# One attention and expert kernel: the projections of a unit put into one run, and the rope at the head of the next unit

## The edit

- On TensorE both pairs of PV of unit n-1 come in one run, between the two rounds of scores. Behind the second round come values of n+1, queries of n+2 and keys of n+2 in one run. The spread and output projection of an ended batch stand between the scores and that run.
- On VectorE the rope of unit n+1 stands at the head of slot n, ahead of all four clips of unit n, with its four operations together (in some units a scale between the products and the sums).
- On ScalarE the copy of PV stands ahead of the third exponential, the copies of the values between the third and the fourth, and the copy of the queries behind the fourth.
- The queries' PSUM bank is now that of PV (4), and values have banks 6 and 7 to themselves; transposes in the units and two routing steps move to bank 4. Waits follow the new order. The number of matmuls, exponentials, clips and rope operations is the same.

```diff
-        PV_B, SUM_B, KEY_P, QUERY_B, VALUE_B = 4, 5, 3, 6, (7, 6)
-        FIRST_QUERY_B, FIRST_VALUE_B = 5, (2, 3)
-        TURN_B = (5, 5, 5, 7, 7)
+        PV_B, SUM_B, KEY_P, QUERY_B, VALUE_B = 4, 5, 3, 4, (6, 7)
+        FIRST_QUERY_B, FIRST_VALUE_B = (5, 4), (2, 3)
+        TURN_B = (4, 5, 5, 4, 4)
         SPREAD_B, SPREAD_LAST_B = (5, 5, 5, 5), (5, 2, 3, 5)
         COMB_B, UP_B, RESULT_B, TURNED_B = (1, 4), (6, 7), (0, 5), (2, 2, 3)
-        ROUTE_B = (7, 3)
+        ROUTE_B = (4, 3)
...
             def queries(n, to=QUERY_B):
                 b, g = divmod(n, G)
-                if n:
-                    pe.wait_ge(k_taken, n + 1)
+                if g == 0:
+                    pe.wait_ge(split_done, b + 1)
+                after(pe, pv_taken, n - 2)
...
             def values(n, half, to=VALUE_B):
                 b, g = divmod(n, G)
                 w = GH * DH
-                if half and n:
-                    pe.wait_ge(q_done, n + 1)
+                if n:
+                    pe.wait_ge(k_taken, n + 1)
                 for t in range(2):
...
-            def weigh(n, pair):
+            def weigh(n):
                 pe.wait_ge(v_done, 2 * n + 2)
-                pe.wait_ge(clip_done, 4 * n + 2 + pair + 1)
-                if pair == 0:
-                    after(pe, pv_taken, n)
-                for kt in range(KT):
-                    for odd in range(2):
-                        h = 2 * pair + odd
-                        ins = mm(bank(PV_B)[DH * odd:DH * odd + DH, pair * NQ:(pair + 1) * NQ],
-                                 v_sb[:, n % 2, kt, h * DH:(h + 1) * DH], e_at(n, kt // 2)[:, h, kt % 2, :],
-                                 start=(kt == 0), stop=(kt == KT - 1))
-                ins.then_inc(pv_done, 1)
+
+                pe.wait_ge(q_done, min(n + 3, UNITS))
+                if n == ROUTE_UNIT[3]:
+                    pe.wait_ge(logits_taken, 1)
+                if n == UNITS - 1:
+                    pe.wait_ge(combT_done, 1)
+                after(pe, pv_taken, n)
+                for pair in range(2):
+                    pe.wait_ge(clip_done, 4 * n + 2 + pair + 1)
+                    for kt in range(KT):
+                        for odd in range(2):
+                            h = 2 * pair + odd
+                            ins = mm(bank(PV_B)[DH * odd:DH * odd + DH, pair * NQ:(pair + 1) * NQ],
+                                     v_sb[:, n % 2, kt, h * DH:(h + 1) * DH], e_at(n, kt // 2)[:, h, kt % 2, :],
+                                     start=(kt == 0), stop=(kt == KT - 1))
+                    ins.then_inc(pv_done, 1)
...
 
             def slot(n):
                 b, s = divmod(n, G)
-                more = n + 1 < UNITS
                 if n == 0:
                     keys(1)
                 scores(n, 0)
-                if more and n:
-                    if n == ROUTE_UNIT[3]:
-                        pe.wait_ge(hT_done, 1)
-                    keys(n + 1)
-                if s == 2 and b:
-                    spread(b - 1, 2)
-                if s == 3 and b:
-                    project(b - 1)
+                if n == 0:
+                    queries(1, FIRST_QUERY_B[1])
                 if n:
-                    weigh(n - 1, 0)
+                    weigh(n - 1)
                 if s == 1 and b:
                     spread(b - 1, 0)
                 scores(n, 1)
-                for i in range(3, len(MORE)):
+
+                for i in range(len(MORE)):
                     if n == TURN_UNIT[i]:
                         turn_more(i)
                 if n in ROUTE_UNIT[2:]:
-                    pe.wait_ge(k_taken, n + 2)
+                    pe.wait_ge(pv_taken, n)
                     route(0, ROUTE_UNIT.index(n) - 2)
                 if n == UNITS - 1:
-                    pe.wait_ge(v_done, 2 * UNITS)
+                    pe.wait_ge(pv_taken, n)
                     route(0, 2)
-                if more:
-                    queries(n + 1)
-                if n:
-                    weigh(n - 1, 1)
-                if s == 1 and b:
-                    spread(b - 1, 1)
+                if s in (1, 2) and b:
+                    spread(b - 1, s)
+                if s == 3 and b:
+                    project(b - 1)
+                if n + 1 < UNITS:
+                    values(n + 1, 0)
+                    values(n + 1, 1)
+                if n + 2 < UNITS:
+                    if n == 0:
+                        pe.wait_ge(q_done, 2)
+                    for i in range(len(MORE)):
+                        if n == TURN_UNIT[i] and TURN_B[i] == PV_B:
+                            pe.wait_ge(affine, i + 1)
+                    if n == ROUTE_UNIT[2]:
+                        pe.wait_ge(hT_done, 1)
+                    queries(n + 2)
+                    keys(n + 2)
                 if s == 2 and b:
                     spread(b - 1, 3)
-                if more:
-                    if n + 1 == TURN_UNIT[3] + 1 or n + 1 == TURN_UNIT[4] + 1:
-                        pe.wait_ge(affine, TURN_UNIT.index(n) + 1)
-                    if n == ROUTE_UNIT[2]:
-                        pe.wait_ge(hT_done, 1)
-                    if n == ROUTE_UNIT[3]:
-                        pe.wait_ge(logits_taken, 1)
-                    values(n + 1, 0)
-                    values(n + 1, 1)
-                if n == 1:
-                    turn_more(0)
-                    turn_more(1)
-                if n == 2:
-                    turn_more(2)
                 if s == 3:
                     sums(n - 3)
                     sums(n - 2)
...
             def slot(n):
                 b, s = divmod(n, G)
-                more = n + 1 < UNITS
                 exps(n, 0, 0)
                 exps(n, 0, 1)
+                if n == 0:
+                    queries_out(1, FIRST_QUERY_B[1])
+                if n == UNITS - 2:
+                    route(0, 1)
                 if n in W_HI_UNIT:
                     w12_hi(W_HI_UNIT.index(n))
                 if n in SPLIT_UNIT:
                     act.wait_ge(affine, (2, 4, 5)[b])
                     latents_hi(b + 1)
                     context_hi(b + 1)
+                if n:
+                    take(n - 1)
                 exps(n, 1, 0)
+                for i in range(len(MORE)):
+                    if n == TURN_UNIT[i]:
+                        affine_more(i)
+                if n + 1 < UNITS:
+                    values_out(n + 1, 0)
+                    values_out(n + 1, 1)
                 exps(n, 1, 1)
-                if n == UNITS - 2:
-                    route(0, 1)
-                if n in TURN_UNIT[3:]:
-                    affine_more(TURN_UNIT.index(n))
+                if n + 2 < UNITS:
+                    queries_out(n + 2)
                 if n == UNITS - 1:
                     route(0, 2)
-                if more:
-                    queries_out(n + 1)
-                if n:
-                    take(n - 1)
-                if more:
-                    values_out(n + 1, 0)
-                    values_out(n + 1, 1)
-                if n == 1:
-                    affine_more(0)
-                    affine_more(1)
-                if n == 2:
-                    affine_more(2)
...
@@ -1040,38 +1034,39 @@
                 more = n + 1 < UNITS
                 if s == 1 and b:
                     reciprocals(b - 1)
-                if s == 2 and b:
-                    scale(b - 1, 1)
-                if n == 0:
-                    rotate_cos(1)
-                    rotate_sin(1)
-                    rotate_sum(1)
-                clip(n, 0, 0)
-                if more and n:
+                if more:
                     rotate_cos(n + 1)
-                clip(n, 0, 1)
-                if more and n:
                     rotate_sin(n + 1)
-                    rotate_sum(n + 1)
                 if s == 1 and b:
                     scale(b - 1, 0)
+                if more:
+                    rotate_sum(n + 1)
+                clip(n, 0, 0)
+                clip(n, 0, 1)
+                if n in SPLIT_UNIT:
+                    split(b + 1)
+                if n == 1:
+                    dve.wait_ge(rstd_done, 3)
+                    normalise_all([(x_rows[:, t, :], x_all[:, t, :], x_slot(t)) for t in range(QT, 3 * QT)], norm_more[1])
+                if n == ROUTE_UNIT[2]:
+                    route(0, "turned")
+                if n == ROUTE_UNIT[3]:
+                    route(0, "split")
+                if s in (1, 2) and b:
+                    scale(b - 1, s)
+                clip(n, 1, 0)
                 if s == 2 and b:
-                    scale(b - 1, 2)
+                    scale(b - 1, 3)
+                if n == ROUTE_UNIT[3]:
+                    route(0, "logits")
+                clip(n, 1, 1)
                 if s == 3 and b:
                     residual(b - 1)
-                if n in SPLIT_UNIT:
-                    split(b + 1)
-                clip(n, 1, 0)
-                clip(n, 1, 1)
```

(25 more changed lines are left out.)

## The computation

```python
lat = layer_norm(layernorm(x), g, b); ctx = layer_norm(ctx_1024, g, b)
q = heads(lat @ Wq); k, v = split(ctx @ Wkv); k = apply_rope(heads(k), cos, sin)
attn = softmax(clip(q @ k.T * 64**-0.5, -11, 11))
x = x + (attn @ v) @ Wo + bo
h = layernorm(x); logits = h @ router_w.T            # the top 2 of 8, softmax of the two
x = x + sum_e combine[e] * (gelu(h @ w1[e].T + b1[e]) @ w2[e].T + b2[e])
```

## Baseline

| | before |
|---|---|
| time, median of 3 runs (lowest to highest) | 311.75 us (310.86 to 312.51) |
| time of the profiled execution, and its span | 310.69 us, 308.9 us |
| busy: TensorE matmuls, weight loads | 286.0 us (93%), 209.0 us (68%) |
| busy: VectorE, ScalarE, GpSimd | 233.5 us (76%), 157.2 us (51%), 176.5 us (57%) |
| chain that ended last | TensorE 49%, VectorE 22%, issue 12%, GpSimd 5%, ScalarE 5% |
| score matmuls, 1024 | 64.3 us busy, first 17.7 us, last 232.4 us |
| granted TensorE clock | 0.999 |

### One profiled run, no edit

How to read it: one execution, slowest core, us unless ns; L and a number is a source line. 1 busy time by engine, 2 the same in 40 slices (tenths; PEclk the granted TensorE clock), 3 DMA queues, 4 the chain that set the end, 5 groups by cost and what they waited for, 6 DMA issues and landing times.

```text
span 308.9 us, 6268 instructions
## 1 busy us (share of the span) xinstructions
PE 286.0 (93%) x2522; PEld 209.0 (68%) x2522; DVE 233.5 (76%) x374; ACT 157.2 (51%) x224; POOL 176.5 (57%) x99
## 2 busy tenths in 40 slices
PE   5768988989999899999999999979899999989995
PEld 5657666756767587676768767657686587757773
DVE  5876969999897957499695759995886767863533
ACT  2655464464655353652554255243627362857762
POOL 2307997656556463756556375355554573867772
PEclk9999999999999999999999999999999999999999
DMA  7970000000003000000000000000000000000101
GB/s 212 346 223 1 2 0 2 3 0 2 2 0 120 18 3 0 3 11 0 2 3 0 2 0 2 2 0 2 1 2 2 0 0 0 4 0 0 36 0 34
DMA packets 7500, 8.05 MB, mean 26 GB/s; under 512 B 912, under 2 KB 6432, under 8 KB 7216
## 3 DMA queue, kind: packets, MB, share of 16 engines
q1 hardware_dynamic: 7472, 7.66, 8.0%
HBM read 7.13 MB, written 0.52 MB: 25 GB/s over the span
## 4 chain that ended last, share of the span: by engine, by line
PE 49%; DVE 22%; issue 12%; POOL 5%; ACT 5%; SPq 5%; DMA 1%; POOLq 0%; DVEq 0%; ACTq 0%
PE ps L433 11%; PE ps L446 9%; PE ps L379 6%; PE ps L381 4%; PE ps L380 4%; DVE e_buf L934 4%; PE ps L481 4%; DVE rope_s L921 3%; DVE k_rot L915 3%; ACT e_buf L730 3%; PE ps L460 2%; DVE cT_all L882 2%; SPq L357 2%; PE ps L637 2%; DVE recip L938 2%
## 5 line engine op out<-in xcount | busy, mean ns | idle before, releaser
L1199 POOL TENSOR_TENSOR half_sum<-e_buf 128x1024 f32<-128x1024 f32 x32 | 79.8, 2495 | 94.8 <-DVE e_buf L934 94.7
L730 ACT ACTIVATE e_buf<-ps 128x1024 f32<-128x1024 f32 x64 | 62.1, 1022 | 85.7 <-PE ps L433 85.7
L934 DVE TENSOR_SCALAR e_buf<-e_buf 128x1024 f32<-128x1024 f32 x64 | 49.0, 781 | 35.8 <-ACT e_buf L730 35.6
L433 PE MATMUL ps<-q_sb,k_rot 32*128 32x256 f32 x1024 | 64.3, 387 | 2.7 <-ACT e_buf L730 2.7
L446 PE MATMUL ps<-e_buf,v_sb 128*64 128x256 f32 x512 | 62.1, 385 | 0.0
L433 PEld LDWEIGHTS ps<-q_sb,k_rot 32*128 32x128 f32 x1024 | 49.3, 184 | 14.3 <-issue 7.8
L1247 POOL TENSOR_TENSOR w_split<-e_buf,w_split 128x512 fp32r<-128x512 f32 x31 | 40.0, 1298 | 17.1 <-ACT w_split L833 13.5
L446 PEld LDWEIGHTS ps<-e_buf,v_sb 128*64 128x64 f32 x512 | 34.0, 136 | 20.5 <-issue 3.8
L1204 POOL TENSOR_TENSOR key_sum<-half_sum 128x1024 f32<-128x1024 f32 x16 | 38.1, 2379 | 1.3
L1134 DVE TENSOR_TENSOR e_buf<-e_buf,ps 128x512 f32<-128x512 f32 x32 | 21.4, 684 | 18.0 <-ACT e_buf L827 15.3
L827 ACT ACTIVATE e_buf<-ps,b_sb 128x512 f32<-128x512 f32 x32 | 22.0, 687 | 12.6 <-PE ps L381 12.6
(11 more groups left out here) (118 smaller groups left out, 485.1 us busy)
## 6 DMA issues: line engine op xcount, KB each, us to landing
w_ffn_raw<-w_t SPq DMA_DIRECT2D x2, 1024.0 KB, 5.3
cT_all<-ctx_in SPq DMA_DIRECT2D x1, 768.0 KB, 8.4
e_buf<-wk SPq DMA_DIRECT2D x1, 512.0 KB, 4.3
e_buf<-wq SPq DMA_DIRECT2D x1, 512.0 KB, 5.2
e_buf<-wv SPq DMA_DIRECT2D x1, 512.0 KB, 6.4
o_sb<-consts SPq DMA_DIRECT2D x1, 512.0 KB
wo_sb<-wo SPq DMA_DIRECT2D x1, 512.0 KB
x_all<-x SPq DMA_DIRECT2D x1, 384.0 KB, 9.2
```

What stands on the lines that cost most here:

```text
L433: ins = mm(bank(h)[:, (kt % 2) * NQ:(kt % 2 + 1) * NQ], k_rot[rows, n % 2, half, kt * P:(kt + 1) * P], q_sb[rows, n % 2, half, :], start=( ...
L730: nc.scalar.activation(e_at(n, r)[:, 2 * i:2 * i + 2, :, :].rearrange("p h k q -> p (h k q)"), flat(ps[i][:, :, :]), ACT.Exp, scale=SCALE) ...
L934: v.tensor_scalar(e, e, E_MIN, E_MAX, ALU.max, ALU.min).then_inc(clip_done, 1)
L1199: nc.gpsimd.tensor_tensor(half_sum[:, r, :, :], e[:, :, 0, :], e[:, :, 1, :], ALU.add).then_inc(half_done, 1)
```

## Forecast, written ahead of the run

TensorE was taken to pace the kernel between first and last scores, VectorE close behind. Savings of 6 and 5.0 us made 11 us (about 301 us); two thirds, 7.5 us, gave 304 us, range 298 to 311 us.

## Measured

Run time went up by 4.4%.

| | before | after |
|---|---|---|
| time, median (lowest to highest) | 311.63 us (310.86 to 312.51) | 325.25 us (324.4 to 326.31) |
| ratio, 95% interval | | 1.0436 (1.0404 to 1.0469) |
| time and span of the profiled execution | 310.69, 308.9 us | 324.4, 322.6 us |
| granted TensorE clock, mean | 0.999 | 0.974 |

The kernel became 4.4% slower. The page of the kernel after: the span, busy time by engine, and of the 40 slices (8.1 us each) the rows of VectorE and of the granted TensorE clock, then the chain by engine.

The account below looks back on a forecast made before the run.

Parts of the forecast that it names:

- two thirds of the sum, 7.5 us: Whole kernel: of 11 us saved on TensorE only 7.5 us were counted, because VectorE is at 9 tenths or more in places.
- the forecast's two terms: On TensorE: 6 us from fewer entries into fp32r projections, and 5.0 us from waits for the rope's product with sin.
- The three projections in one run, 2 x 0.2 us a unit: TensorE, each unit: two entries from fp32 matmuls into fp32r projections go, 0.2 us each, about 15 units, 6 us.
- The waits for the rope, 5.0 us: TensorE's waits for the rope's product with sin, ahead of queries and transposes, go: 2.6 + 2.4 = 5.0 us.
- The units' load on VectorE: Slices 7 to 10, some later: VectorE at 9 tenths or more, so TensorE waits for clips; unit 4's keys wanted in slot 2.
- The rope's sums beside GpSimd's adds, the strongest other way, 14 us to 316 us: VectorE, slot head: second rope sum 1.56 not 0.68 us, 14 us more, VectorE sets pace; 0.12 for slower by over 0.5%.

## Review

### Why the prediction was wrong

304 us were forecast, 298 to 311 as the range, and faster. Measured were 325.25 us against 311.63 us, slower by 4.4%.

**The main cause.** The change puts the output projection of an ended batch behind both rounds of scores, and on VectorE the residual, which reads the projection's result out of PSUM, behind all four clips. TensorE's sums for the denominators wait for the residual, and they stand in its queue right ahead of the next unit's scores; in units 7, 11 and 15 TensorE stood still for 8.4 us in all, and in unit 8 ran at the low clock (32 scores in 3.80 instead of 2.01 us). Of the 2.69 us in unit 7, 2.33 are the residual's addition of the bias, which took 0.42 us before the change and now runs beside a GpSimd add; it reads no PSUM, but the sums wait for its semaphore. What moving the semaphore alone would give was not run. With the projection and the residual alone put back, the kernel took 316.62 us, 8.6 us less. The second cause is the transpose of the next batch's context rows, moved ahead of values, queries and keys in unit 1: it waits 5.2 us for GpSimd, and with it the whole run of projections. With the first two transposes alone put back to the end of that slot the kernel took 320.47 us; with projection, residual and transposes put back it took 308.01 us, which is 17.2 us less than the change and 1.3% less than before it.

**The step that failed** is the use of the regular unit for all sixteen. The forecast added up what a unit saves and took a discount for VectorE's load ("I take two thirds of the sum, 7.5 us"). Work that only some units have stands in the sum at nothing, without a reason: it never followed the batch-end work and the transposes to their new places, though the diff moves them. It asked whether each engine had time enough, and not what stands at the head of an in-order queue when its data come late. Nine units (3 to 6, 9, 10, 12 to 14) became 7.0 us shorter together; six others, at or behind the moved pieces, became 20 us longer, and the sum of the two makes most of the 13.6 us. That the 7.0 us lie near the forecast 7.5 us is in part luck: one of the forecast's two terms was only half there (below), and with the three pieces put back the whole kernel gained 3.6 us, half of the forecast. Unit 5 then takes 16.3 us instead of 13.1, with a wait of TensorE of 2.5 us for the reciprocals and the low clock behind it.

**The three projections in one run, 2 x 0.2 us a unit.** Half right. In the kernel after, the chain of waits through slot 8 (start us, us, what) is this; the first row is an entry from the scores, the second the first of the queries, the third the first of the keys, the fourth a follower among the keys.

```profile
144.65 0.32 PE ps L379
...
146.27 0.12 PE ps L379
...
146.99 0.46 PE ps L379
147.44 0.23 PE ps L380
```

Values enter at 0.32 us as before. The queries behind them pay nothing (0.12 us). The keys still take 0.46 us for a first matmul of 0.23 us: they use the PSUM banks of the values and must wait until ScalarE has copied these out, a wait of up to 0.2 us on the weight load in nine units (1.5 us in all). In slot 13, at 218.44 us, there is no such wait, and the keys start 0.12 us behind the start of the last matmul of the queries. So one of the two entries was saved, and the other became a wait for a bank.

**The waits for the rope, 5.0 us.** Right in that TensorE has no such wait left after the change. But others came: 2.5 us for the reciprocals and 1.5 us of scores for an exponential, so the 5.0 us were not all won.

**The units' load on VectorE.** The prediction feared that the keys of unit 4, now wanted in slot 2, would meet VectorE at its busiest. TensorE did wait 3.7 us there for VectorE's split of the batch into high and low parts, but only since unit 1 was late: with the transposes put back that wait is gone, and putting the split earlier on top of that gave no gain (309.85 us against 308.01).

**The rope's sums beside GpSimd's adds, the strongest other way, 14 us to 316 us.** It said that the second rope sum would become as long as the first beside GpSimd's adds, and VectorE the pace. The slower side was right, the mechanism wrong. The two sums took 0.95 and 1.09 us on average after, 2.04 us together, where they had taken 1.56 and 0.68 us, 2.24 us together. It was the clips that became longer, 0.78 to 0.93 us each: 8.6 us of VectorE's 17 us more busy time. The costliest groups, the first of before, the others of after:

```profile
L934 DVE TENSOR_SCALAR e_buf<-e_buf 128x1024 f32<-128x1024 f32 x64 | 49.0, 781 | 35.8 <-ACT e_buf L730 35.6
...
L928 DVE TENSOR_SCALAR e_buf<-e_buf 128x1024 f32<-128x1024 f32 x64 | 57.6, 928 | 26.7 <-ACT e_buf L727 26.7
...
L923 DVE TENSOR_TENSOR k_rot<-k_rot,rope_s 128x512 f32<-128x512 f32 x16 | 17.4, 1089 | 0.0
...
L922 DVE TENSOR_TENSOR k_rot<-k_rot,rope_s 128x512 f32<-128x512 f32 x16 | 15.2, 953 | 1.7 <-DVE rope_s L915 0.5
```

The kind of meeting that it named did cost time, but at another sum: the bias addition of the residual, 2.33 instead of 0.42 us, with TensorE waiting for it. VectorE's load did not set the pace: with projection, residual and transposes put back VectorE was busy for 252.5 us and the kernel took 308.01 us.

### What to carry to other kernels

When a software pipeline is reordered, cost the units with extra work one by one: for each such piece ask what it waits for, and what stands behind it on the same in-order queue. A producer put late on one engine (here the residual behind the fourth clip) closes a ring if its consumer stands ahead of the work that feeds the engines before it. Look also at which of its operations raises the semaphore: here it is the last, 2.4 us behind the one after which the bank is free. A table of unit lengths, before and after, separates gain from loss, and a good change can hide behind two bad placements: here 4.4% slower became 1.3% faster with projection, residual and transposes put back.

### What was not expected of the hardware

- A stop of 2.69 us on TensorE cost about as much again: behind it the sums took 1.93 instead of 1.07 us and the next scores 3.80 instead of 2.01 us, 2.7 us together, at the lower clock level. It need not be so: the stop in unit 11 was as long, the granted clock stayed at 1.00 (188 to 196 us), and nothing behind it was slower.

```profile
191.47 1.07 PE L467 MATMUL ps<-key_sum,sel_sum_minus 128*32 128x256 f32 x16 [2.69 <-DVE x_all L952]
...
192.47 2.01 PE L434 MATMUL ps<-q_sb,k_rot 32*128 32x256 f32 x32
```

- A VectorE sum of two SBUF operands takes 0.68 us alone and 2.72 us when it starts at 120.28 us beside a GpSimd add that runs from 120.10 to 122.45 us; it ends 0.55 us after the add, as if it had stood still until then. The Trainium skill, "SBUF — State Buffer", section "SBUF: two separate sides", says that the two engines take their shared ports by an exclusive lock, and that the one that comes second "fully blocks"; this case's trace agrees, with those 2.72 us, and with the bias addition that took 0.42 us before and 2.33 us beside an add. The rope's products, with one operand in PSUM, took 1.21 us on average both before and after.
